# Gated linear attention and a low-rank feed-forward on eight cores: the prefix first, the gate as one softplus, tile sums outward from the middle

## The diff under test

- The prefix's tokens are loaded, normed, transposed and gated ahead of the own ones; two loads are issued by ScalarE's queue instead of SyncE's.
- The gate's log-sigmoid was a minimum with zero less the logarithm of one plus an exponential of an absolute value (three passes of ScalarE and one of VectorE for each half). It is now one Softplus of the negated argument. Softplus, the exponentials and Silu are asked for in three tables.
- The sums within an own tile were one scan of 128 steps each and a subtraction of the middle's value. They are now two scans of 64 steps, one forward and one backward from the middle, into a tile of 129 columns whose middle is zero.
- The own norm moves from VectorE to ScalarE, with a small product (`norm_shift`) on VectorE.
- One quarter of the gate's second weight is copied to a second place by a DMA instead of a second subtraction on GpSimd. The order of GpSimd's subtractions for the split weights changes, and every PSUM bank is placed anew.
- The squares of the heads go to a tile of their own, and the second half of the feed-forward's hidden values too.

The core of the diff (what it takes out is in the kernel above, and longer stretches of it are left out here):

```diff
-        cum, mid = sb("cum", P, MC, T), sb("mid", P, MC, T)
-        eb, enb, e_mid = sb("eb", P, MC, T), sb("enb", P, MC, T), sb("e_mid", P, MC, NT)
+        cum = sb("cum", P, MC, NT, P + 1)
+        eb, enb = sb("eb", P, MC, NT, P + 1), sb("enb", P, MC, NT, P + 1)
+        e_mid, e_end = enb[:, :, :, 0], eb[:, :, :, P]
         fade = sb("fade", P, MC, NT - 1)
         qg, k_tok = sb("qg", P, MC, T), sb("k_tok", P, NT - 1, DK)
-        kg = enb
+        kg = enb[:, :, :, 1:]
...
+        WARM_BANK = 7
+        XT_BANKS = ((5, 6), (0, 1))
+        LOW_BANK = (2, 2)
+        Z_BANK = ((0, 1), (0, 1))
+        KPRE_BANK, K_BANK, Q_BANK = (3, 4), (7, 5), (2, 6)
+        V_BANK = (0, 1, 0, 1)
+        KH_TOK_BANK, XK_BANK, STATE0_BANK = (3, 4), 0, 0
+        G_BANK = (1, 0, 1, 0)
+        K_TOK_BANK, KV_BANK = (3, 4), (3, 4)
+        SCORE_BANK = ((7, 5), (2, 6))
...
+        def decayed_keys(m, j):
+            return kg[:, m, j, :]
+        def by_tile(t, m):
+            return t[:, m, :].rearrange("p (t s) -> p t s", s=P)
+        def by_tile_bank(b):
+            return banks[b][:, :].rearrange("p (t s) -> p t s", s=P)
...
+            load_tokens(PRE, x_pre)
+            load("wk", raw["wk"][:, :, :], wk_d)
             load_tokens(OWN, x_own)
-            load("wk", raw["wk"][:, :, :], wk_d)
-            load_tokens(PRE, x_pre)
-            load("small", pack[:, :], small)
-            load("wq", raw["wq"][:, :, :], wq_d)
...
+            pool.wait_ge(consts, 2)
+            pool.wait_ge(after_zero, 2)
+            pool.wait_ge(probs_zero, 1)
+            pool.wait_ge(w2_hi, 1)
+            pool.tensor_tensor(w2_split[LOW:2 * LOW, :], w2[LOW:2 * LOW, :], w2_split[LOW:2 * LOW, :].bitcast(F32), ALU.subtract).then_inc(w2_lo, 1)
+            pool.wait_ge(w2_lo, 1)
+            norm_scale(PRE, (0, 1))
+            norm_scale(PRE, (2, 3))
+            norm_scale(OWN, (0, 1))
+            norm_scale(OWN, (2, 3))
+            pool.wait_ge(shift_done, 2)
             weight_lo("wk")
             weight_lo("wq")
...
+            pool.wait_ge(after_done, MC)
             weight_lo("wv")
...
             pool.wait_ge(xn_hi, 1)
             pool.tensor_tensor(flat(xn_split[1][:, :, :]), flat(xn[PRE][:, :, :]), flat(xn_split[0][:, :, :]).bitcast(F32),
                                ALU.subtract).then_inc(xn_lo, 1)
+            weight_lo("wg")
...
-            act.preload_act_table_set("natural_log_exp_and_others")
+            for name, dst, src in (("small", pack[:, :], small), ("wq", raw["wq"][:, :, :], wq_d)):
+                act.dma_start(dst, src).then_inc(in_of[name], 16)
+            act.preload_act_table_set("softplus")
...
+            def norm(js):
+                act.wait_ge(shift_done, js[0] // 2 + 1)
+                for j in js:
+                    act.activation(xn[OWN][:, j, :], x[OWN][:, j, :], ACT.Identity, bias=shift[:, j:j + 1], scale=rstd[OWN][:, j:j + 1]).then_inc(xn_done[OWN], 1)
             def take_low(g):
                 act.wait_ge(low_ps[g], 1)
                 act.activation(lowT[g][:, :], banks[LOW_BANK[g]][:, :], ACT.Copy).then_inc(low_hi[g], 1)
                 for m in range(MC):
                     act.wait_ge(z_ps[g], m + 1)
...
+                    act.activation(soft[g][:, m, :], banks[Z_BANK[g][m]][:, :], ACT.Softplus, bias=neg_bias[:, m:m + 1], scale=-1.0).then_inc(soft_done[g], 1)
...
-            weight_hi("wk")
-            take_xT(OWN)
             act.wait_ge(in_of["small"], 16)
             act.activation(w1_split[:, :, :, :], w1, ACT.Copy).then_inc(w1_hi, 1)
+            act.activation(w2_split[:, :], w2, ACT.Copy).then_inc(w2_hi, 1)
+            act.activation(neg_bias[:, :], gate_bias, ACT.Copy, scale=-1.0).then_inc(neg_done, 1)
+            act.wait_ge(w2_lo, 1)
+            act.dma_start(w2_split[3 * LOW:4 * LOW, :].bitcast(F32), w2_split[LOW:2 * LOW, :].bitcast(F32)).then_inc(w2_again, 16)
             weight_hi("wq")
-            act.activation(w2_split[:, :], w2, ACT.Copy).then_inc(w2_hi, 1)
+            weight_hi("wk")
+            take_xT(PRE)
+            norm((0, 1))
+            norm((2, 3))
+            take_low(PRE)
+            take_xT(OWN)
+            act.wait_ge(neg_done, 1)
+            soft_gates(PRE)
+            take_low(OWN)
             weight_hi("wv")
-            take_low(OWN)
             soft_gates(OWN)
...
+            act.preload_act_table_set("exp_and_others")
             act.wait_ge(after_zero, 1)
             for m in range(MC):
                 act.wait_ge(after_done, m + 1)
-                act.activation(e_after[:, m, :], after[:, m, 0:T], ACT.Exp, scale=1.0 / GATE_NORM).then_inc(e_after_done, 1)
-            act.preload_act_table_set("silu_and_others")
+                act.activation(e_after[:, m, :], after[:, m, 0:T], ACT.Exp, scale=-1.0 / GATE_NORM).then_inc(e_after_done, 1)
+            take_values(0)
+            act.wait_ge(after_zero, 2)
+            for m in range(MC):
+                act.wait_ge(cum_done, 2 * NT * (m + 1))
+                act.activation(enb[:, m, :, :], cum[:, m, :, :], ACT.Exp, scale=1.0 / GATE_NORM).then_inc(enb_done, 1)
+                act.activation(eb[:, m, :, :], cum[:, m, :, :], ACT.Exp, scale=-1.0 / GATE_NORM).then_inc(eb_done, 1)
+            take_values(1)
             for b in range(2):
                 act.wait_ge(kh_tok_ps, b + 1)
                 act.activation(flat(kh_tok[0][:, 2 * b:2 * b + 2, :]), banks[KH_TOK_BANK[b]][:, :], ACT.Copy).then_inc(kh_tok_hi, 1)
+            take_values(2)
+            take_values(3)
+            act.preload_act_table_set("silu_and_others")
...
+            def norm_shift(js, n):
+                at = slice(js[0], js[-1] + 1)
+                dve.wait_ge(rstd_done[OWN], n)
+                dve.scalar_tensor_tensor(out=shift[:, at], in0=mv[OWN][:, at, 0], scalar=-1.0, in1=rstd[OWN][:, at],
+                                         op0=ALU.mult, op1=ALU.mult).then_inc(shift_done, 1)
...
+            def scan_after(m):
+                dve.wait_ge(soft_done[PRE], m + 1)
+                dve.tensor_tensor_scan(after[:, m, 1:], one[:, 0:1].to_broadcast([P, T]), soft[PRE][:, m, :], 0.0, ALU.mult, ALU.add).then_inc(after_done, 1)
+            def scan_cum(m):
+                dve.wait_ge(soft_done[OWN], m + 1)
+                ones = one[:, 0:1].to_broadcast([P, MID])
+                for j in range(NT):
+                    g = soft[OWN][:, m, j * P:(j + 1) * P]
+                    dve.tensor_tensor_scan(cum[:, m, j, MID + 1:], ones, g[:, MID:], 0.0, ALU.mult, ALU.add).then_inc(cum_done, 1)
+                    dve.tensor_tensor_scan(cum[:, m, j, MID - 1::-1], ones, g[:, MID - 1::-1], 0.0, ALU.mult, ALU.subtract).then_inc(cum_done, 1)
+            norm_moments(PRE, (0, 1))
+            norm_moments(PRE, (2, 3))
+            norm(PRE, (0, 1), 1)
+            dve.wait_ge(w1_hi, 1)
+            dve.tensor_tensor(w1_split[:, :, :, R:], w1[:, :, :, R:], w1_split[:, :, :, R:].bitcast(F32), ALU.subtract).then_inc(w1_lo, 1)
+            norm(PRE, (2, 3), 2)
             norm_moments(OWN, (0, 1))
             norm_moments(OWN, (2, 3))
...
+            rest_xT(PRE, (0,))
+            norm_shift((0, 1), 1)
+            rest_xT(PRE, (1,))
+            norm_shift((2, 3), 2)
+            low_rest(PRE)
+            rest_xT(OWN, (0, 1))
+            dve.wait_ge(consts, 1)
+            for m in range(MC):
+                scan_after(m)
             low_rest(OWN)
...
             dve.tensor_copy(flat(xn_split[0][:, :, :]), flat(xn[PRE][:, :, :])).then_inc(xn_hi, 1)
-            for m in range(MC):
-                dve.wait_ge(log_done[PRE], m + 1)
-                dve.wait_ge(minz_done[PRE], m + 1)
-                dve.tensor_tensor_scan(after[:, m, 1:], minz[PRE][:, m, :], soft[PRE][:, m, :], 0.0, ALU.add, ALU.subtract).then_inc(after_done, 1)
             for m in range(MC):
                 dve.wait_ge(kpre_ps, m + 1)
                 dve.wait_ge(e_after_done, m + 1)
                 dve.tensor_tensor(kh[:, m, :], banks[KPRE_BANK[m]][:, :], e_after[:, m, :], ALU.mult).then_inc(kh_done, 1)
-            dve.wait_ge(in_of["wo"], 16)
-            dve.tensor_scalar(flat(raw["wo"][:, :, :]), flat(raw["wo"][:, :, :]), norm_w[:, 0:1], float(dv) ** 0.5,
-                              ALU.mult, ALU.mult).then_inc(wo_scaled, 1)
+            for m in range(MC):
+                scan_cum(m)
+            def scaled_output():
+                dve.wait_ge(in_of["wo"], 16)
+                dve.tensor_scalar(flat(raw["wo"][:, :, :]), flat(raw["wo"][:, :, :]), norm_w[:, 0:1], float(dv) ** 0.5,
+                                  ALU.mult, ALU.mult).then_inc(wo_scaled, 1)
+            weight_hi("wg")
+            scaled_output()
             weight_hi("v1")
+            def decayed(m):
+                dve.wait_ge(k_ps, m + 1)
+                dve.wait_ge(enb_done, m + 1)
+                dve.tensor_tensor(kg[:, m, :, :], by_tile_bank(K_BANK[m]), kg[:, m, :, :], ALU.mult).then_inc(kg_done, 1)
```

(178 more changed lines are left out.)

79 lines of the change are left out of this document (7 added, 72 removed).

## The computation

```python
def layer(x):
    x = x + attention(_layernorm(x))
    return x + ffn(_layernorm(x))

# attention
q, k, v = x @ Wq, x @ Wk, x @ Wv
gk = jax.nn.log_sigmoid(x @ gk_w1 @ gk_w2 + gk_b2) / 16
def step(Hst, inp):
    qi, ki, vi, bi = inp                      # bi: running sum of gc within the chunk
    qg = qi * jnp.exp(bi) * scale
    kg = ki * jnp.exp(-bi)
    o_inter = jnp.einsum('bhcd,bhde->bhce', qg, Hst)
    A = jnp.einsum('bhtd,bhsd->bhts', qg, kg) * causal
    o_intra = jnp.einsum('bhts,bhse->bhte', A, vi)
    b_last = bi[:, :, -1:, :]
    kH = ki * jnp.exp(b_last - bi)
    H_new = jnp.exp(b_last).transpose(0, 1, 3, 2) * Hst + jnp.einsum('bhcd,bhce->bhde', kH, vi)
    return (H_new, o_inter + o_intra)
o = o / jnp.sqrt(jnp.mean(o * o, -1, keepdims=True) + EPS) * g_norm_w
g = x @ Wg
out = (o * g * jax.nn.sigmoid(g)) @ Wo

# ffn
out = gelu(x @ U1 @ V1 + b1) @ U2 @ V2 + b2
```

## Baseline

| | |
|---|---|
| time, median of 3 runs | 87.62 us (87.62 to 88.15) |
| span of the profiled execution, slowest core | 85.3 us (cores: 84.1 to 85.3) |
| TensorE matmuls busy | 71.8 us, 84% of the span |
| VectorE busy | 58.7 us, 69% |
| ScalarE busy | 40.5 us, 47% |
| GpSimd busy | 33.7 us, 39% |
| chain that ended last | TensorE 44%, VectorE 29%, ScalarE 6% |

### One profiled run, no edit

How to read it: one execution, slowest core, us unless ns; L and a number is a source line. 1 busy time by engine, 2 the same in 40 slices (tenths; PEclk the granted TensorE clock), 3 DMA queues, 4 the chain that set the end, 5 groups by cost and what they waited for, 6 DMA issues and landing times.

```text
span 85.3 us, 1342 instructions; the slowest of 8 cores (84.1 to 85.3 us)
## 1 busy us (share of the span) xinstructions
PE 71.8 (84%) x472; PEld 60.4 (71%) x472; DVE 58.7 (69%) x126; ACT 40.5 (47%) x100; POOL 33.7 (39%) x50
## 2 busy tenths in 40 slices
PE   5962699999999999007999999999999899799940
PEld 5952499876768876007899999778998688468620
DVE  0139979599999999998795068337996985340360
ACT  6002484279559990236512300699627429419000
POOL 6409429970000087901902930098407725400000
PEclk9999999999999999985559999999999999999999
DMA  0679999988000000000000000000000000000042
GB/s 15 164 225 297 295 282 294 339 182 126 9 8 0 4 0 0 0 0 0 4 0 8 0 0 0 0 0 0 0 8 0 0 0 0 0 0 8 0 151 95
DMA packets 3110, 5.36 MB, mean 63 GB/s; under 512 B 352, under 2 KB 1888, under 8 KB 3104
## 3 DMA queue, kind: packets, MB, share of 16 engines
q1 hardware_dynamic: 3104, 5.28, 22.2%
HBM read 4.75 MB, written 0.52 MB: 62 GB/s over the span
## 4 chain that ended last, share of the span: by engine, by line
PE 44%; DVE 29%; ACT 6%; issue 6%; DMA 5%; POOL 3%; POOLq 1%; SPq 0%; DVEq 0%
DMA x_own<-x_own_dram 5%; DVE after L547 5%; PE bank L774 5%; PE bank L901 5%; PE bank L816 4%; PE bank L732 4%; DVE xn_pre L479 4%; PE bank L761 3%; PE bank L687 3%; PE bank L826 3%; DVE xn_own L632 2%; PE bank L909 2%; PE bank L689 2%; PE bank L688 2%; PE bank L871 2%
## 5 line engine op out<-in xcount | busy, mean ns | idle before, releaser
L359 ACT ACTIVATE cum<-bank 128x128 f32<-128x128 f32 x16 | 4.2, 292 | 6.6 <-PE bank L826 6.5
L614 DVE SCALAR_TENSOR_TENSOR gate<-bank,rrms,gate 128x128 f32<-128x128 f32 x16 | 4.5, 345 | 3.1 <-POOL rrms L304 2.6
L761 PE MATMUL bank<-ident,e_after 128*128 128x128 f32 x8 | 2.0, 424 | 5.1 <-DVE e_after L551 5.1
L914 PE MATMUL bank<-zeros 128*128 128x128 f32 x22 | 5.3, 428 | 1.1 <-POOL zeros L237 1.1
L914 PEld LDWEIGHTS bank<-zeros 128*128 128x128 f32 x22 | 4.9, 332 | 1.1 <-POOL zeros L237 1.1
L761 PEld LDWEIGHTS bank<-ident,e_after 128*128 128x128 f32 x8 | 1.6, 221 | 5.5 <-DVE e_after L551 5.5
L467 DVE BATCH_NORM_STATS2 stats_own<-x_own 128x6 f32<-128x256 f32 x4 | 1.6, 414 | 5.3 <-DMA x_own<-x_own_dram 5.3
L697 PE MATMUL bank<-ident,xn_own 128*128 128x128 f32 x8 | 2.2, 431 | 3.0 <-DVE xn_own L479 3.0
L547 DVE TENSOR_TENSOR_SCAN after<-minz,soft 128x512 f32<-128x512 f32 x2 | 4.4, 2255 | 0.0
L891 PE MATMUL bank<-lowT_own,v_hi 128*128 128x256 f32 x16 | 4.2, 298 | 0.0
L304 POOL TENSOR_TENSOR rrms<-meansq,neg_half 128x4 f32<-128x4 f32 x4 | 4.0, 1010 | 0.3
(11 more groups left out here) (177 smaller groups left out, 238.8 us busy)
## 6 DMA issues: line engine op xcount, KB each, us to landing
x_own<-x_own_dram SPq DMA_DIRECT2D x4, 128.0 KB, 4.3
x_pre<-x_pre_dram SPq DMA_DIRECT2D x2, 256.0 KB, 5.0
wv<-wv_dram SPq DMA_DIRECT2D x1, 512.0 KB, 7.9
wg<-wg_dram SPq DMA_DIRECT2D x1, 512.0 KB, 8.8
wo<-wo_dram SPq DMA_DIRECT2D x1, 512.0 KB, 9.9
v<-v_dram SPq DMA_DIRECT2D x1, 512.0 KB, 10.6
out<-x_pre SPq DMA_DIRECT2D x4, 128.0 KB, 2.0
wk<-wk_dram SPq DMA_DIRECT2D x1, 256.0 KB, 4.9
```

What stands on the lines that cost most here:

```text
L359: s = act.activation(sq[:, hh, e], banks[SCORE_BANK[pair][hh]][:, e], ACT.Square, accum_out=ssq[:, j, 2 * m + hh:2 * m + hh + 1])
L614: yj = dve.scalar_tensor_tensor(out=y[:, j, e], in0=banks[SCORE_BANK[pair][hh]][:, i * dv:(i + 1) * dv], scalar=rrms[:, j, 2 * m + hh:2 * ...
L761: s = nc.tensor.transpose(banks[bank][:, at:at + P], tile(t, m, j), ident[:, :])
L914: mm(banks[WARM_BANK][:, 0:P], zeros[:, :], zeros[:, :], start=True, stop=True)
```

## Timing with the edit

Faster: a run takes 5.0% less time than it did.

| kernel | median us | ratio to before in the same call (95% interval) |
|---|---|---|
| before | 87.62 (87.52 to 88.15, 5 runs) | 1 |
| after | 83.47 (83.14 to 84.40, 5 runs) | 0.950 (0.945 to 0.955) |

The medians differ by 4.15 us (87.62 - 83.47), and the ratio says 5.0%. Ratios leave out launches in which the cores of one die took over 1% longer than those of the other (two of the five of after, three of the four with the old gate in experiment 4), which is why 0.950 is not exactly 83.47 / 87.62. The profiled execution of after took 83.3 us, and its slowest core has a span of 81.6 us (cores: 78.8 to 81.6).

The account below looks back on a forecast made before the run. TensorE was taken to run densely from 11 us on, save one hole of 5.07 us with low clock behind it. 8.0 us gained less about 5 lost made 3.2 net: 84.4 us, range 81.3 to 88.3.

Parts of the forecast that it names:

- What makes the hole: TensorE ahead of the prefix's key transposes: late prefix costs 8.0 us, 5.07 idle plus 2.9 of low clock.
- That putting the prefix first is what pays: Prefix first with a shorter gate: scans run during the own keys' projection, so hole and low clock, 8.0 us, go.
- TensorE short by 1 us behind the prefix scans: Own gate's low-rank rest stands behind both prefix scans (4.43 us), leaving TensorE short of work for about 1 us.
- 2 us lost at the start, as pauses: First projections pause because VectorE has the own moments ahead of the prefix's rests; estimated 2 us.
- 2 us lost to the value copies: Fourth value projection and the product of prefix and keys wait for value copies, about 2 us.
- The rest as before: From the border state on, TensorE's order and work are unchanged, so the gain should last to the end.
- Two holes of 3 us or more with the low clock behind each, as the way to end slower: Serial VectorE and ScalarE chain from prefix scans to value copies; about 89.5 us; slower by over 1% given 0.14.

Follow-up runs that it names:

- experiment 4: The kernel after with the gate as before (absolute value, exponential, logarithm, minimum, scans with two full operands); 87.27 us, beside 87.41 for the kernel before.

## Looking back

### Why the prediction was right in size and wrong in cause

The measured 83.47 us lies within 81.3 to 88.3, 0.9 us from the 84.4 forecast. The steps:

- **What makes the hole: wrong.** The prediction put the 5.07 us without work ahead of the transposes of the prefix's keys, and the low clock behind them, 8.0 us together, down to the late prefix, and counted its two scans as 4.43 us of work. They are 2.4 us of work. The rest was the second scan standing behind a GpSimd subtraction (3.30 us against 1.21 for its twin), and the mean of the two hid it. With one wait added to the old kernel, so that GpSimd starts behind the scans, both took 1.2 us, the hole fell from 5.1 to 3.0 us and the time to 84.47 us, from 87.41.
- **That putting the prefix first is what pays: wrong.** The prediction named the shorter gate beside it, but gave it no price of its own. With own tokens first, and only the short gate and that one wait put into the old kernel, it took 83.00 us, 0.950 of before (0.943 to 0.956): the ratio of the whole change. **The main cause of the 4.15 us is the removed collision of VectorE and GpSimd at the prefix scans together with the shorter gate. Put into the old kernel, the wait alone gave 0.970 of its time, the gate alone 0.992 (since the scans then collided more), and both 0.950.** Taken out of the new kernel they show as well: with the old gate it took 87.27 us, no faster than before (87.41), and with the collision put back 84.58 us, 0.967 of before. Prefix first, outward sums, the moved norm, twice as many warm-up products at the start and the placing of banks together bring nothing measurable on top; which of them gains and which loses was not taken apart.
- **TensorE short by 1 us behind the prefix scans: it did not come,** by the same misreading. The scans took 2.33 us and TensorE ran through from 19.5 to 32 us without a gap. With the collision put back into the new kernel the gap was there, 1.8 us.
- **2 us lost at the start, as pauses: right in size, but the clock was left out.** The first projection started at 12.30 us instead of 10.97, 1.3 us later. On the three cores with the full clock TensorE then paused for 0.7 us, waiting for the prefix's rests, as forecast; that makes 2.0 us. The slowest core had the low clock on top, after idle spells of 1.7, 0.8 and 0.6 us: from the first projection to the first product of the own keys it took 8.07 us, and the three cores 6.02 to 6.05, so 2.0 us more. Against that, the old kernel had run slowly at this place too. Its first 16 key products of 256 columns took 3.33 us (10.97 to 14.30), and 8 more of the same size behind them 0.95 us, so 1.4 us were lost. The profile has the granted clock of this core at 1.00 there; core 0, at 0.50, ran the same products at the same pace, 0.21 us apart. In all the start cost 1.3 + 0.7 + 2.0 - 1.4 = 2.6 us more than before.

Slowest core before, and slowest core after:

```profile
10.97 0.56 PE L732 MATMUL bank<-xT_own_hi,wk_hi 128*128 128x256 f32 x1
...
14.30 0.63 PE L709 MATMUL bank<-xT_own_hi,w_split 128*128 128x512 f32 x2
...
15.23 1.11 PE L740 MATMUL bank<-xT_own_lo,wk_hi 128*128 128x256 f32 x8
16.18 0.40 PE L732 MATMUL bank<-xT_own_hi,wq_hi 128*128 128x512 f32 x1
```

```profile
12.30 2.04 PE L737 MATMUL bank<-xT_pre_hi,wk_hi 128*128 128x512 f32 x4 [0.56 <-ACT xT_pre_hi L336]
...
20.37 1.09 PE L737 MATMUL bank<-xT_own_hi,wk_hi 128*128 128x512 f32 x4
```

- **2 us lost to the value copies: right.** The fourth value projection waited 1.36 us and the product of prefix and keys 0.69 us, 2.05 together.
- **The rest as before: right.** From the state's products with the first pair's queries (53.03 us before, 49.70 after) to the last addition (82.00 and 78.67) both kernels need 28.97 us on their slowest core.
- **Two holes of 3 us or more with the low clock behind each, as the way to end slower: it did not come.** The idle time there was 2.05 us and the clock stayed at 1.00. With the old gate in the new kernel it came in part: 4.3 us without work and a clock of 0.51 behind it on the slowest core.

The balance up to the state's products is 53.03 - 49.70 = 3.3 us. By the items above it is 8.0 for hole and low clock, less 2.6 at the start and 2.05 for the copies: 3.35 us. Of the other 0.8 us of the 4.15, 0.4 lie behind the last addition, and the rest is the difference between spans and medians.

So the course of the new kernel is the one that was forecast: the hole is gone, and 4.65 of the 8.0 us are given back. But the old order with the short gate and the wait comes to the same time in another way: it keeps a hole of 2.1 us and has no waits for value copies, which are 2.05 us in the new one. The number came near by luck in two respects. The start cost 0.6 us more than forecast, and against it stood the 1 us behind the scans that did not come. And the two things that made the gain, the short gate and the scans that no longer wait, came in the same change as the order, to which the prediction gave the gain.

### What to carry to other kernels

Where a group's mean is well above that of its equals, look at its single executions before calling it work. The views of waits do not show this one, as the profile counts it as busy time; the sign here was a VectorE instruction that ended about one of its normal lengths behind a GpSimd instruction (1.1 us for the scans, 0.56 for the cast). Try a wait on GpSimd first, before reordering the kernel; here one such wait brought 3.0%, and a rewritten order nothing beyond it and the shorter gate. And look where the moved GpSimd work lands: with both subtractions moved behind the scans, a later cast went from 0.69 to 2.86 us, and the time was no better (84.53 us) than with one moved (84.47).

### What the runs showed of the hardware

- Where nothing on GpSimd held it, a scan of 128 x 512 took 1.19 to 1.23 us with two full operands as with one broadcast, with add and subtract as with multiply and add; 64 columns took 0.27 us, with starts 0.18 us apart.
- The collision works on both sides: the scan was held for up to 2.2 us (3.39 against 1.19), and GpSimd's subtraction, begun inside a scan, took 3.19 us instead of 2.38. A scan with a broadcast operand was held as one with two full operands was (3.31 and 3.30 us).
- The clock followed the holes. Behind the old kernel's hole of 5.1 us it was low on all eight cores, 0.50 to 0.65 from 39 to 43 us. From 30 to 50 us its mean over the eight cores was 0.85 there, 0.91 with the added wait (hole of 3.0 us), 0.94 with the wait and the short gate (2.1 us, and three cores at 1.00 throughout), and 1.00 in the new kernel (2.05 us in two pieces).
- The granted clock of the profile did not always tell the pace: in the old kernel products of 256 columns ran 0.21 us apart until 13.9 us and 0.12 us apart from then on, on a core whose granted clock is 1.00 over the whole stretch.
- One Softplus over 128 x 512 from PSUM took 0.63 us on ScalarE, where absolute value, exponential and logarithm took 1.8 us (0.63 + 0.58 + 0.58).
